# Attention inside one fused block: the batches of products one step later in each pair, and the exponentials two steps behind their minima

## The chip, the cores and the metric

The kernel is one program on one core of a Trainium2 chip. The metric is the device time of one launch in microseconds, given as the median of several runs. Lower is better.

## The reference, cut to what matters

The reference is one transformer block with modulated layer norms, on x of shape (2, 2048, 512) in float32: grouped attention (16 heads in 4 groups, head size 32) and then a routed feed-forward part (8 experts, 2 per token). Only the attention matters here:

```python
q = (x @ Wq.T).reshape(B, S, G, rep, D)         # B 2, S 2048, G 4, rep 4, D 32
k = (x @ Wk.T).reshape(B, S, G, D)
v = (x @ Wv.T).reshape(B, S, G, D)
dist = jnp.sqrt(jnp.maximum(i - j, 0))
bias = -slopes[:, None, None] * dist            # -inf where j > i
scores = jnp.einsum('bqgrd,bkgd->bgrqk', q, k) * scale + bias
attn = jax.nn.softmax(scores, axis=-1)
o = jnp.einsum('bgrqk,bkgd->bqgrd', attn, v).reshape(B, S, Hd)
```

## The kernel before, in words

The program has five stages one after the other: modulation and projections, attention, output projection and gate, routing, experts. The change is in the function `attention` alone.

Attention treats 8 units (2 batches by 4 groups of heads). The 2048 queries of a unit are 16 blocks of 128, and block 15-p is joined with block p into pair p, p from 0 to 7. Because the attention is causal, a pair always has 17 key blocks: 16-p of the big query block and p+1 of the small one. So there are 64 pairs, and each has 17 steps, one for each key block. All four heads of the group are done in each step.

For every pair the work of one head is cut into pieces, 12 for the four heads. Pieces 0, 2, 4 and 6 are the first 1024 keys of the big query block (one for each head), pieces 1, 3, 5 and 7 are the rest of its keys, 1024-128p columns, and pieces 8 to 11 are the small query block, 128(p+1) columns. The text writes S0 to S11, M0 to M11 and so on with the number of the piece, and T0 to T16 and so on with the number of the step:

- **S**, the scores of a piece (TensorE, line 721): one matmul, or two for more than 512 columns, into one of two PSUM buffers of two banks each, taken in turn. S of a piece therefore waits until M of the piece two before it has read the same buffer (line 718).
- **M**, the minimum of a piece (VectorE, line 620): it adds the distance bias, writes the sum to SBUF (`xs`) and leaves the row minimum in `mn` (the scores are kept with the sign turned round). A VectorE read of its accumulator follows it.
- **E**, the exponential (ScalarE, line 669) in place, with the row sum. The long ones E1, E3, E5 and E7 take both pieces of a head's big query block, E8 to E11 one small piece each. E waits for the M of its number.
- **T**, four transposes of 128x128, one for each head, of one key block of the exponentials (TensorE, line 746), into one of three PSUM banks in turn. At step 12 there follows **R**, two transposes of the widened reciprocals (line 769), which takes a bank in the same turn. So T or R waits until the bank's entry three before it has been copied out (line 744, 767). T0 also waits for the four long exponentials of its pair.
- **C**, the copy of a step's bank into one of ten slots of `pt`, by ScalarE (line 685) or VectorE (line 630) as the string `DRAINER` says: VectorE takes steps 2, 5, 8, 11, 14 and 16. A copy waits until the products of the step ten before it are done. ScalarE also copies R's bank (line 691, called **W** here), at step 13.
- **P**, the products of transposed probabilities and values (TensorE, line 758), 8 matmul records for a step. They are issued in batches of several steps, as `BATCHES` says.
- **N**, the normalisation of a pair's output (VectorE, line 643), at step 3 of the next pair, once all products of its pair are done.

TensorE works ahead: while the steps of a pair run, the S, M and E are those of the pair after it. `pieces_of(step)` spreads the 12 pieces over the 17 steps: S0 is at step 1, S1 at 2, S2 at 4, S3 at 5, S4 at 7, S5 at 8, S6 at 9, S7 at 11, S8 at 12, S9 at 14, S10 at 15 and S11 at 16. Each engine runs its own list in the order written out in the loops: TensorE in each step T, then (R), then S, then a batch if there is one; VectorE copy, minima, then N at step 3 and the reciprocals at step 6; ScalarE W at step 13, then the copy, and then the exponentials of the pieces of an earlier step. In the kernel before these are the pieces of one step earlier. No engine passes over a waiting instruction in its list.

In what follows, "pair p" is the pair whose T and P are running; its S, M and E belong to the next pair, so their widths are those of pair p+1 (of pair 0 when p is 7).

Of the kernel before, what the change touches and what calls it, by code (L numbers as in the profile page):

```python
# [451 lines left out]
BLOCKS = NB + 1  # L452
HALVES = 3 * REP
DRAINER = "AADAADAADAADAADAD"
BATCHES = {2: range(12, 17), 6: range(0, 4), 10: range(4, 8), 14: range(8, 12)}
SLOPES = ((2.0 ** (-8.0 / H)) ** np.arange(1, H + 1)).astype(np.float32)


# [21 lines left out]
def half_of(n):  # L480

    return (n // 2, n % 2) if n < 2 * REP else (n - 2 * REP, 2)


def number_of(r, h):
    return 2 * r + h if h < 2 else 2 * REP + r


def attention(nc, q_dram, k_dram, o_dram, dist, ident, v_all):
# [2 lines left out]
    pairs = [Pair(n) for n in range(PAIRS)]  # L492
    TR, PR, XR = 3, 10, 2
    LEAD = HALVES

    def pieces_by(step):

        return min(PAIRS * HALVES, (step + 1) * HALVES // BLOCKS + LEAD)

    def pieces_of(step):  # L500
        return range(pieces_by(step - 1), pieces_by(step))
# [10 lines left out]
    with ExitStack() as ctx:  # L512
# [33 lines left out]
        def bank(*entry):  # L546
            return tp[banks[entry] % TR]

        with nc.Block() as block:
# [55 lines left out]
            def _(dve):  # L605
# [40 lines left out]
                dve.wait_ge(const_in, 2 * 16)  # L646
                for hs in range(LEAD):
                    minimum(hs)
# [12 lines left out]
            @block.scalar  # L661
            def _(act):
                def exponential(n, small, r):
                    pair = pairs[n]
                    a, b = (pair.split * P, S + P) if small else (0, pair.split * P)
                    act.wait_ge(min_done, n * HALVES + number_of(r, 1 + small) + 1)
                    if r == 0 and not small and n >= 2:
                        act.wait_ge(rec_done, n - 1)
                    nc.scalar.activation(xs[:, n % XR, r, a:b], xs[:, n % XR, r, a:b], ACT.Exp, scale=-1.0,  # L669
                                         bias=mn[:, n % XR, r, 1 + small:2 + small],  # L670
                                         accum_out=sums[:, n % 2, small, r:r + 1]).then_inc(exp_done, 1)

                def after(pieces):
                    for hs in pieces:
                        n, k = divmod(hs, HALVES)
                        r, h = half_of(k)
                        if h:
                            exponential(n, h - 1, r)

                def copy(n, b):  # L680
                    s = n * BLOCKS + b
                    act.wait_ge(tr_done, s + 1)
                    if s >= PR:
                        act.wait_ge(pv_done, s - PR + 1)
                    nc.scalar.activation(pt[:, s % PR, :], bank(n, b)[:], ACT.Copy).then_inc(copied["A"], 1)  # L685

                def reciprocals(n):
                    act.wait_ge(rtr_done, n + 1)
                    if n >= 2:
                        act.wait_ge(o_done, n - 1)  # L690
                    nc.scalar.activation(rt[:, n % 2, :], bank(n, "sums")[:, 0:2 * P], ACT.Copy).then_inc(rt_done, 1)  # L691

                after(range(LEAD))
                for n in range(PAIRS):
                    for b in range(BLOCKS):
                        if b == 13:
                            reciprocals(n)
                        if DRAINER[b] == "A":
                            copy(n, b)
                        if n or b:  # L700
                            after(pieces_of(n * BLOCKS + b - 1))

            @block.tensor
            def _(pe):
                pe.wait_ge(const_in, 2 * 16)

                def scores(hs):
                    n, k = divmod(hs, HALVES)
                    r, h = half_of(k)
                    pair = pairs[n]  # L710
                    qb, a, b, _ = pair.part(h)
                    if k == 0:
                        if pair.pair == 0:
                            pe.wait_ge(k_in[pair.u % 2], (pair.u // 2 + 1) * 64)
                        if n % 2 == 0:
                            pe.wait_ge(q_in[pair.load % 2], (pair.load // 2 + 1) * 128)
                    if hs >= 2:
                        pe.wait_ge(min_done, hs - 1)
                    for c in range(a, b, WIDE):
                        e = min(b, c + WIDE)  # L720
                        last = nc.tensor.matmul(sp_ps[hs % 2][:, c - a:e - a],  # L721
                                                qp[:, pair.load % 2, r, h // 2, qb % 2 * P:(qb % 2 + 1) * P],
                                                kp[:, pair.u % 2, c:e], start=True, stop=True)
                    last.then_inc(qk_done, 1)

                def wait_copy(n, b):
                    s = n * BLOCKS + b
                    pe.wait_ge(copied[DRAINER[b]], drains[DRAINER[b]].index(s) + 1)

                def wait_bank(*entry):  # L730
                    if banks[entry] >= TR:
                        n, b = entries[banks[entry] - TR]
                        if b == "sums":
                            pe.wait_ge(rt_done, n + 1)
                        else:
                            wait_copy(n, b)

                def transposes(n, b):
                    pair = pairs[n]
                    if b == 0:  # L740
                        pe.wait_ge(exp_done, n * 2 * REP + REP)
                    if b == pair.split:
                        pe.wait_ge(exp_done, (n + 1) * 2 * REP)
                    wait_bank(n, b)
                    for r in range(REP):
                        last = nc.tensor.transpose(bank(n, b)[:, r * P:(r + 1) * P],  # L746
                                                   xs[:, n % XR, r, b * P:(b + 1) * P], idn[:])
                    last.then_inc(tr_done, 1)

                def products(n, b):  # L750
                    pair = pairs[n]
                    s = n * BLOCKS + b
                    small, c = pair.key_block(b)
                    wait_copy(n, b)
                    if b == 0 and n:
                        pe.wait_ge(o_done, n)
                    for r in range(REP):
                        last = nc.tensor.matmul(op[r * D:(r + 1) * D, small, :],  # L758
                                                v_all[:, pair.batch * NB + c, pair.group * D:(pair.group + 1) * D],
                                                pt[:, s % PR, r * P:(r + 1) * P], start=(c == 0),  # L760
                                                stop=(c == (pair.small if small else pair.big)),
                                                tile_position=(0, r * D))
                    last.then_inc(pv_done, 1)

                def reciprocals(n):
                    pe.wait_ge(recw_done, n + 1)
                    wait_bank(n, "sums")
                    for k in range(2):
                        last = nc.tensor.transpose(bank(n, "sums")[:, k * P:(k + 1) * P],
                                                   recw[:, n % 2, k * REP:(k + 1) * REP, :].rearrange("p r d -> p (r d)"),  # L770
                                                   idn[:])
                    last.then_inc(rtr_done, 1)

                for hs in range(LEAD):
                    scores(hs)
                for n in range(PAIRS):
                    for b in range(BLOCKS):
                        transposes(n, b)
                        if b == 12:
                            reciprocals(n)  # L780
                        for hs in pieces_of(n * BLOCKS + b):
                            scores(hs)
                        if b in BATCHES and (n or b > 2):
                            for k in BATCHES[b]:
                                products(n - (b == 2), k)
                for k in BATCHES[2]:
                    products(PAIRS - 1, k)


def mix_and_gate(nc, x, o_dram, wo_t, gate_w_t, gate_b, gate_bias, ident, rows_bc, top_v, top_i, out, h2_dram,  # L790
# [3 lines left out]
    RX, RH, RT, RO, RP = 8, 4, 2, 8, 4  # L794
    LEAD = SUP + RP - 1
    BODY = 2 * SUP
    with ExitStack() as ctx:
# [39 lines left out]
        with nc.Block() as block:  # L837
# [29 lines left out]
            def _(pe):  # L867
# [32 lines left out]
                def body(n, more):  # L900
                    for l in range(BODY):
                        transposes(n, l)
                        if l + LEAD < BODY:
                            project(n, l + LEAD)
# [751 lines left out]
```

## Time and profile before

| | us |
|---|---|
| median of 3 runs | 2140.16 (2138.67 to 2141.88) |
| the profiled execution, its own time | 2139.16 |
| its span in the profile | 2137.4 |
| attention, from T0 of the first pair to the end of its last products | 271 to 1420 of the span |

Over the whole span TensorE is busy 1909.9 us (89%), VectorE 1519.8 us (71%), ScalarE 1215.9 us (57%) and GpSimd 300.0 us (14%). The time of the profiled execution is 1.0 us under the median. A unit of eight pairs repeats almost exactly from the second unit on, so one unit is read in detail: the fourth, 704.05 to 848.10 us, whose pair 3 begins at 757.92, pair 4 at 775.36, pair 6 at 810.51 and pair 7 at 828.46.

### The profile page before, as it was taken

How to read it: one execution, taken by the hardware profiler on the slowest of the kernel's cores; microseconds unless marked ns; L12 is line 12 of the kernel's file. 1: busy time of each engine (PE TensorE's matmuls, PEld its weight loads, DVE VectorE, ACT ScalarE, POOL GpSimd, SP SyncE). 2: the span in 40 equal slices, each digit the busy share in tenths (PEclk: the TensorE clock that was granted, in tenths of full speed). 3: DMA queues.
4: the chain of work that ended last, by engine and by line, in shares of the span. 5: the costliest groups of instructions: out<-in, count | busy, mean ns of one | idle time of the engine just before them, and what ended most of it. 6: DMA issues, size and time to landing. Idle time of an engine off the chain costs nothing. (4 is left out here: it accounts for less than half of the span.)

```text
span 2137.4 us, 49163 instructions
## 1 busy us (share of the span) xinstructions
PE 1909.9 (89%) x17520; PEld 1369.9 (64%) x17521; DVE 1519.8 (71%) x3313; ACT 1215.9 (57%) x2287; POOL 300.0 (14%) x340
## 2 busy tenths in 40 slices
PE   3999699999999999999999999959994499999996
PEld 0555378778777787787777877745553355555553
DVE  3555278888888888888888888856775566666665
ACT  1222288888888888888888888840111522222221
POOL 0000000000000000000000000000000145554543
PEclk7999799999999999999999999989995599999998
DMA  7453512121121121211211211125676345555554
GB/s 267 144 163 124 141 26 68 29 68 30 46 50 47 29 69 29 51 46 44 53 47 30 58 39 31 27 71 188 215 233 220 82 73 97 90 93 91 95 91 60
DMA packets 119230, 184.64 MB, mean 86 GB/s; under 512 B 19468, under 2 KB 70668, under 8 KB 116248
## 3 DMA queue, kind: packets, MB, share of 16 engines
q1 hardware_dynamic: 78072, 97.48, 16.4%
q0 software_dynamic: 20224, 46.74, 11.7%
q10 hardware_dynamic: 20736, 37.76, 5.0%
q8 instruction: 126, 2.06, 0.4%
q14 instruction: 72, 0.59, 0.1%
HBM read 116.63 MB, written 65.30 MB: 85 GB/s over the span
## 5 line engine op out<-in xcount | busy, mean ns | idle before, releaser
L669 ACT ACTIVATE a_xs<-a_xs,a_mn 128x1664 f32<-128x1664 f32 (+15 forms) x512 | 614.4, 1202 | 96.9 <-DVE a_mn L620 95.4
L746 PE MATMUL a_t<-a_idn,a_xs 128*128 128x128 f32 x4352 | 633.0, 277 | 14.4 <-ACT a_rt L691 9.9
L620 DVE CUSTOM_DVE_ANT_0 a_xs<-a_s,a_dist 128x1024 f32<-128x1024 f32 (+7 forms) x512 | 503.7, 988 | 188.4 <-PE a_s L721 185.3
L746 PEld LDWEIGHTS a_t<-a_idn,a_xs 128*128 128x128 f32 x4352 | 497.1, 141 | 126.8 <-issue 32.3
L721 PE MATMUL a_s<-a_kp,a_qp 128*128 128x512 f32 (+3 forms) x1280 | 449.0, 416 | 51.5 <-DVE a_mn L620 32.7
L685 ACT ACTIVATE a_pt<-a_t 128x512 f32<-128x512 f32 x704 | 397.6, 588 | 80.8 <-PE a_t L746 80.0
L630 DVE COPY a_pt<-a_t 128x512 f32<-128x512 f32 x384 | 264.1, 688 | 43.1 <-PE a_t L746 42.8
L758 PE MATMUL a_o<-a_pt,v_all 128*32 128x128 f32 x8704 | 290.7, 275 | 0.0
L721 PEld LDWEIGHTS a_s<-a_kp,a_qp 128*128 128x128 f32 x1280 | 205.4, 193 | 78.7 <-DVE a_mn L620 59.3
L758 PEld LDWEIGHTS a_o<-a_pt,v_all 128*32 128x32 f32 x8704 | 221.9, 109 | 48.9 <-issue 37.1
L586 POOL COPY a_recw<-a_rec 128x256 f32<-128x256 f32 x64 | 25.6, 401 | 1312.0 <-DVE a_rec L636 1312.0
L620 DVE CUSTOM_DVE_ANT_0 a_xs<-a_s,a_dist,a_mn 128x1024 f32<-128x1024 f32 (+7 forms) x256 | 207.1, 809 | 1.1 <-PE a_s L721 1.0
L1386 PE MATMUL e_py<-w,e_hzt 128*128 x432 | 197.2, 592 | 0.7 <-ACT e_hzt L1424 0.7
L1368 PE MATMUL e_pz<-w,e_xtt 128*128 x576 | 183.7, 462 | 0.0
L1431 ACT ACTIVATE e_th<-e_z 128x352 f32<-128x352 f32 x72 | 35.7, 496 | 200.4 <-DVE e_z L1464 200.4
L880 PE MATMUL g_pp<-g_wo,g_ot 128*128 (+1 forms) x256 | 121.2, 622 | 30.6 <-DVE g_wo L924 23.6
L1520 POOL DMA_INDIRECT out<-e_ys,slot_row x72 | 115.1, 1598 | 207.1 <-DMA out<-e_ys,slot_row 175.6
L1386 PEld LDWEIGHTS e_py<-w,e_hzt 128*128 128x128 f32 x432 | 82.0, 190 | 84.8 <-issue 69.8
L1368 PEld LDWEIGHTS e_pz<-w,e_xtt 128*128 128x128 f32 x576 | 104.7, 192 | 46.3 <-issue 1.0
L1511 POOL DMA_INDIRECT e_xt<-h_dram,slot_token x72 | 90.5, 1257 | 296.0 <-PEq L1345 274.4
L422 PE MATMUL p_po<-p_ht,p_wq 128*128 128x512 f32 x256 | 117.6, 605 | 0.8 <-ACT p_ht L341 0.8
L1482 DVE SCALAR_TENSOR_TENSOR e_part<-e_yb,e_xt,rows_bc 128x512 f32<-128x512 f32 x144 | 102.0, 749 | 16.2 <-DVE e_yb L1476 16.2
(142 smaller groups left out, 1555.8 us busy)
## 6 DMA issues: line engine op xcount, KB each, us to landing
a_qp<-q_dram SPq DMA_DIRECT2D x256, 128.0 KB, 3.2
p_xt<-x SPq DMA_DIRECT2D x32, 256.0 KB, 3.2
q_dram<-p_hi ACTq DMA_DIRECT2D x32, 256.0 KB, 2.5
q_dram<-p_lo ACTq DMA_DIRECT2D x32, 256.0 KB, 2.8
a_kp<-k_dram SPq DMA_DIRECT2D x32, 256.0 KB, 5.6
o_dram<-a_os POOLq DMA_DIRECT2D x128, 64.0 KB, 1.8
g_ot<-o_dram SPq DMA_DIRECT2D x32, 256.0 KB, 3.9
g_xt<-x SPq DMA_DIRECT2D x32, 256.0 KB, 2.8
```

What stands on the lines that cost most here:

```text
L422: last = nc.tensor.matmul(po[bank][:], w, ht[:, u, c, :], start=(c == 0), stop=(c == C - 1))
L620: nc.vector.tensor_tensor_reduce(out=xs[:, n % XR, r, row:row + b - a], in0=sp_ps[hs % 2][:, 0:b - a], in1=dst[:, off + a:off + b], scale= ...
L630: nc.vector.tensor_copy(pt[:, s % PR, :], bank(n, b)[:]).then_inc(copied["D"], 1)
L669: nc.scalar.activation(xs[:, n % XR, r, a:b], xs[:, n % XR, r, a:b], ACT.Exp, scale=-1.0, bias=mn[:, n % XR, r, 1 + small:2 + small], accu ...
L685: nc.scalar.activation(pt[:, s % PR, :], bank(n, b)[:], ACT.Copy).then_inc(copied["A"], 1)
L721: last = nc.tensor.matmul(sp_ps[hs % 2][:, c - a:e - a], qp[:, pair.load % 2, r, h // 2, qb % 2 * P:(qb % 2 + 1) * P], kp[:, pair.u % 2, c ...
L746: last = nc.tensor.transpose(bank(n, b)[:, r * P:(r + 1) * P], xs[:, n % XR, r, b * P:(b + 1) * P], idn[:])
L758: last = nc.tensor.matmul(op[r * D:(r + 1) * D, small, :], v_all[:, pair.batch * NB + c, pair.group * D:(pair.group + 1) * D], pt[:, s % P ...
L880: last = nc.tensor.matmul(pp[l % RP][:], ot[:, l % RO, g, :], w, start=(g == 0), stop=(g == G - 1))
L1368: last = nc.tensor.matmul(pz[l % 2][:, 0:HF], xtt[:, l % 2, c, :], w1[:, c, bass.ds(e * HF, HF)], start=(c == 0), stop=(c == C - 1))
L1386: last = nc.tensor.matmul(py[l % 2][:], hzt[:, l % 2, c * P:(c + 1) * P], w2[:, c, bass.ds(e * DM, DM)], start=(c == 0), stop=(c == len(HC ...
L1520: pool.indirect_dma_start(out, bass.IndirectOffsetOnAxis(ap=slot_row[:, k:k + 1], axis=0), ys[:, k % RY, :], None, bounds_check=(NT + 1) * ...
```

## The change

The table of batches is moved by one step and its cuts by one step: before, steps 12 to 16 of the pair before are multiplied at step 2, and steps 0 to 3, 4 to 7 and 8 to 11 at steps 6, 10 and 14. Now steps 13 to 16 of the pair before are multiplied at step 3, and 0 to 4, 5 to 8 and 9 to 12 at steps 7, 11 and 15. The exponentials stand in ScalarE's list two steps after the step of their piece in place of one.

```diff
-BATCHES = {2: range(12, 17), 6: range(0, 4), 10: range(4, 8), 14: range(8, 12)}
+BATCHES = {3: range(13, 17), 7: range(0, 5), 11: range(5, 9), 15: range(9, 13)}
...
+    EXP_LAG = 2
...
-                        if n or b:
-                            after(pieces_of(n * BLOCKS + b - 1))
+                        if n or b >= EXP_LAG:
+                            after(pieces_of(n * BLOCKS + b - EXP_LAG))
...
-                        if b in BATCHES and (n or b > 2):
+                        if b in BATCHES and (n or b > 3):
                             for k in BATCHES[b]:
-                                products(n - (b == 2), k)
-                for k in BATCHES[2]:
+                                products(n - (b == 3), k)
+                for k in BATCHES[3]:
                     products(PAIRS - 1, k)
```

## Rows read from the trace of the kernel before

**Rows 1.** Busy time in a stretch: one unit of eight pairs.

```profile
core 0: us, PE busy (x) PEld busy (x) DVE busy (x) ACT busy (x) POOL busy (x), PEclk, DMA share, GB/s
...
704.05:848.10 144.05, 137.07 (x1811) 112.84 (x1810) 118.77 (x257) 124.79 (x225) 11.73 (x24) 1.00 0.18 46
```

**Rows 2.** Who waited for whom, same unit: total us, times, longest.

```profile
ACT a_xs L669 <- DVE a_mn L620: 9.5, 21, 0.7
...
PE a_s L721 <- DVE a_mn L620: 3.7, 10, 0.5
```

**Rows 3.** Timeline of TensorE, pair 3, steps 6 to 9: start, us, instruction.

```profile
763.33 0.60 PE L746 MATMUL a_t<-a_idn,a_xs 128*128 128x128 f32 x4
763.85 1.08 PE L758 MATMUL a_o<-a_pt,v_all 128*32 128x128 f32 x32
764.87 0.66 PE L746 MATMUL a_t<-a_idn,a_xs 128*128 128x128 f32 x4
765.28 0.71 PE L721 MATMUL a_s<-a_kp,a_qp 128*128 128x512 f32 x2
765.82 0.60 PE L746 MATMUL a_t<-a_idn,a_xs 128*128 128x128 f32 x4
766.18 0.48 PE L721 MATMUL a_s<-a_kp,a_qp 128*128 128x512 f32 x1
766.49 0.60 PE L746 MATMUL a_t<-a_idn,a_xs 128*128 128x128 f32 x4
767.49 0.73 PE L721 MATMUL a_s<-a_kp,a_qp 128*128 128x512 f32 x2 [0.40 <-DVE a_mn L620]
```

**Rows 4.** Timeline of TensorE, pair 6: a batch, T3 with T4, S2.

```profile
813.03 1.30 PE L758 MATMUL a_o<-a_pt,v_all 128*32 128x128 f32 x40
814.26 1.09 PE L746 MATMUL a_t<-a_idn,a_xs 128*128 128x128 f32 x8
815.11 0.71 PE L721 MATMUL a_s<-a_kp,a_qp 128*128 128x512 f32 x2
```

**Rows 5.** Timeline of VectorE, pair 3: M3, reciprocals, M4, C8, M5.

```profile
764.78 0.74 DVE L620 CUSTOM_DVE_ANT_0 a_xs<-a_s,a_dist,a_mn 128x512 f32<-128x512 f32 x1
...
765.45 0.20 DVE L636 RECIPROCAL a_rec<-a_sums 128x8 f32<-128x8 f32 x1
766.20 1.23 DVE L620 CUSTOM_DVE_ANT_0 a_xs<-a_s,a_dist 128x1024 f32<-128x1024 f32 x1 [0.55 <-PE a_s L721]
...
767.35 0.69 DVE L630 COPY a_pt<-a_t 128x512 f32<-128x512 f32 x1
767.96 0.74 DVE L620 CUSTOM_DVE_ANT_0 a_xs<-a_s,a_dist,a_mn 128x512 f32<-128x512 f32 x1
```

**Rows 6.** Groups by shape, VectorE, whole attention: count, busy us, mean ns, idle.

```profile
L620 DVE CUSTOM_DVE_ANT_0 a_xs<-a_s,a_dist,a_mn 128x1024 f32<-128x1024 f32 x28 | 35.8, 1278 | 0.0
...
L620 DVE CUSTOM_DVE_ANT_0 a_xs<-a_s,a_dist,a_mn 128x128 f32<-128x128 f32 x32 | 10.9, 342 | 0.0
```

**Rows 7.** Timeline of ScalarE, pair 4: C10 and C12.

```profile
787.59 0.58 ACT L685 ACTIVATE a_pt<-a_t 128x512 f32<-128x512 f32 x1
788.42 0.60 ACT L685 ACTIVATE a_pt<-a_t 128x512 f32<-128x512 f32 x1 [0.25 <-PE a_t L746]
```

**Rows 8.** Timeline of TensorE, pair 4: T12, R, S8.

```profile
787.78 0.60 PE L746 MATMUL a_t<-a_idn,a_xs 128*128 128x128 f32 x4
788.31 0.41 PE L769 MATMUL a_t<-a_idn,a_recw 128*128 128x128 f32 x2
788.47 0.59 PE L721 MATMUL a_s<-a_kp,a_qp 128*128 128x512 f32 x2
```

**Rows 9.** Timeline of ScalarE, pair 7: E7, C13, E8.

```profile
844.60 2.00 ACT L669 ACTIVATE a_xs<-a_xs,a_mn 128x2048 f32<-128x2048 f32 x1 [0.43 <-DVE a_mn L620]
...
846.86 0.59 ACT L685 ACTIVATE a_pt<-a_t 128x512 f32<-128x512 f32 x1
847.34 0.40 ACT L669 ACTIVATE a_xs<-a_xs,a_mn 128x128 f32<-128x128 f32 x1
```

**Rows 10.** Timeline of TensorE, pair 7: T15.

```profile
847.02 0.66 PE L746 MATMUL a_t<-a_idn,a_xs 128*128 128x128 f32 x4 [0.74 <-ACT a_rt L691]
```

## The prediction, made before the changed kernel ran

> **What bounds the kernel now.** I read the stretches first. In a unit of eight pairs (144.05 us) TensorE is busy 137.07 us, ScalarE 124.79, VectorE 118.77, at a granted clock of 1.00, that is 2.4 GHz [rows 1]. So attention looks bound by TensorE. But the ends of matmuls are modelled, so I went on to the timeline and counted from start to start. A step without a wait costs the same wherever it stands, and these are the intervals [rows 3]: T to S 0.36 (765.82 to 766.18), 0.41 when T follows a batch (764.87 to 765.28); S of 1024 columns to T 0.54, of 512 to T 0.31, so 0.057 for 128 columns and 0.14 at 128; T to a batch 0.52; a batch of four steps to T 1.02. A batch of five takes 1.23, and T to T 0.85-0.05-0.36 = 0.44 [rows 4]; a batch after T or S costs 0.52-0.44 = 0.08 more than a T would. R to S is 0.16 [rows 8]; T12 after a batch to R I take as 0.44+0.05.
>
> Tally of a pair in the new order, with pair 3's widths: four T-T 1.76, eight T-S 2.88, three T-S after a batch 1.23, T12-R 0.49, T3-batch 0.52, R-S8 0.16; S-T of S0, S2, S6 1.62, of S1, S3, S5 0.93, of S8, S9, S11 1.11; S-batch of S4, S7, S10 0.62+0.39+0.45; batches 3x1.02+1.23. That is 16.48 us. All pairs have the same number of columns, 17 blocks for each head, so a unit needs 131.8 us and the remaining 144.05-131.8 = 12.2 us are waits of TensorE.
>
> Where they stand: S6 in pair 3 starts 1.00 after T9 in place of 0.36, a wait of 0.64, and the releaser is a minimum [rows 3]. S4, S5, S6 come in three steps in a row with no batch among them, and S6 needs M4 off its buffer. M4 starts 0.92 after S4 (765.28 to 766.20 [rows 3, 5]) and S6 1.29 after M4 (767.49 [rows 3]): S6 cannot come earlier than 2.21 after S4, while TensorE gets there in 0.54+0.36+0.31+0.36 = 1.57. The other kind stands at steps 10, 12 and 15: ScalarE sits before a long E whose minimum is late (9.5 us in the unit [rows 2]) with the copies that TensorE needs queued behind it. In pair 7, T15 waits for W by 0.74 [rows 10], which stood behind the 2.00 us E7 [rows 9].
>
> **The change part by part.** Nothing is removed or added: the same products, copies, minima and exponentials, and no DMA is issued elsewhere except that N, and the store behind it, come after the step-3 batch. N was free to run before M2 and still is: the batch ends about 1.1 us after its start [rows 3], M2 can begin only 1.02+0.41+0.92 = 2.35 after it, and N's turn falls between. The ring of ten slots is no tighter: a copy needed its products at least three steps before (C5 the batch at 2), now also three (C6 at 3, C10 at 7). Key and query loads wait for scores, whose order is unchanged.
>
> *S6, gained.* The batch of five now lies between S4 and S5: from S4 to S6 TensorE needs 0.62+1.23+0.41+0.31+0.36 = 2.93, over 2.21. The wait goes.
>
> *ScalarE, gained.* C7 now stands before E3, C10 before E5, and W and C13 before E7, so T10, R and T15 no longer wait for a long E. A copy takes 0.48 to the next instruction (846.86 to 847.34 [rows 9]), it starts 0.64 after its T (787.78 to 788.42 [rows 7, 8]), and the bank is free for TensorE 0.72 after the copy starts (787.59 to 788.31 [rows 7, 8]).
>
> *New waits.* Five places remain; I walked each chain with the same intervals. Let s be S-T of the odd pieces: 0.54 at pair 7, 0.48 at pair 0, and 0.057 less for each pair on to 0.14 at pair 6.
>
> 1. S4 on M2. The batch that stood between (at step 6) is gone. S4 may start 2.21 after S2; TensorE needs 0.54+0.36+s+0.44+0.36 = 1.70+s. Waits for pairs 0 to 6: 0.03, 0.08, 0.14, 0.20, 0.26, 0.31, 0.37; pair 7 none. Sum 1.4.
> 2. S7 on M5. VectorE from S2: 0.92, M2 1.15 (766.20 to 767.35), C5 0.61, M3, reciprocals 0.20, M4 1.15, C8 0.61, M5 and 0.14 [rows 5], so 4.78+2m. M of 1024 is 1.28 to end [rows 6] and 0.07 less to the next instruction (0.74 against 0.67 [rows 5]), so m is 1.20 at pair 7 and falls 0.13 for each 128 columns [rows 6]. TensorE comes there S4+3.97+s. Waits: pair 7 0.43, pair 0 0.26, pair 1 0.05. Sum 0.7.
> 3. S1 of pair 7 on M11: its pieces S8 to S11, issued in pair 6, have 1024 columns. VectorE: 0.92+1.15+0.61+1.15+1.15+0.61+1.29 = 6.88 after S8; TensorE 6.54. Wait 0.3.
> 4. T14 on C12: at T12+0.69+0.72 = 1.41, TensorE 1.09 plus S8-T. Pairs 7, 0, 1, 2: 0.18, 0.12, 0.07, 0.01. Sum 0.4.
> 5. T1 of the next pair on C15, which now stands behind E7 and E8 back to back. E7+E8 is 2.40 in every pair (2.00+0.40 [rows 9]; one grows as the other shrinks). C15 frees its bank at T13+0.64+0.48+2.40+0.72 = 4.24; TensorE is there after 3.12 plus three S-T of the short pieces plus the wait of item 4. After pairs 7, 0, 1, 2, 3: 0.52, 0.41, 0.29, 0.18, 0.01. Sum 1.4. T0 on E7 is near it (T13+3.2 against 3.3 in pair 7) and takes no more.
>
> Together 4.3 us in a unit where 12.2 stood: 7.9 us saved, times eight 63. The last pair has no scores and no minima, so pair 7's saving (19.6-16.5-0.9, about 2.2) falls out once: 61 us.
>
> A sentence on headroom: by its busy row TensorE idles only 144.05-137.07 = 6.98 us in the unit, or 56 us in attention [rows 1], which is less than what I claim. The Trainium skill, "Perfetto Trace Analysis", section Identifying the Most-Contended Engine, says that matmul busy time is a poor measure of headroom because matmuls are pipelined, and prefers the busy share of weight loads. That is 112.84 of 144.05, 78% [rows 1], so the trace leaves room for more than 56 us. The same section tells one to optimise the engine of highest occupancy first, whose work this change leaves alone; taken by itself that would give no change.
>
> **The rivals.**
> *TensorE is the bound as its busy row says.* Then at most the 6.98 us in a unit can be had, and with the same new share (4.3 of 12.2 stays) 4.5 us: 36 us in all, 2103. For it: 95% busy. Against: the S6 gap of 1.00 where 0.36 stands elsewhere counts as only 0.40 idle. The section of the Trainium skill named above speaks against it as well. 0.10.
>
> *All waits go.* At 131.8 us for a unit VectorE and ScalarE still have 13 and 7 us to spare [rows 1], and if the chains of items 1 to 5 are shorter than I hold, 12.2x8 = 98 us go: 2042. Against: items 1 and 5 are sums of measured intervals. 0.08.
>
> *The waits are moved, not removed.* ScalarE's list as a whole, 124.79 us [rows 1], and its coupling to T could set the pace: 2140. (The rule on occupancy in that section of the Trainium skill would give the same.) For it: a copy held late holds the T, which holds the next copy. Against: in the new order no copy but C12, C15 and C0, C1 waits behind an exponential. 0.04.
>
> *Slower: C15 behind E7 and E8.* If C13 starts not 0.64 after T13 but late, because E5, C12 and W are late, T1 of every pair waits by as much. The place is T1; it decides from (12.2-4.3)/8 = 1.0 us for each pair on, and at 1.5 us the unit loses 12-7.9 = 4.1 us, 33 us in all: 2173. For it: ScalarE has 95% of the new pace to fill (15.6 of 16.5). Against: E5 of pair 7, the longest, ends near T10+3.2, and C12 may start at T10+0.44+0.36+0.62+1.02+0.69 = 3.1. 0.06.
>
> **How the numbers follow.** The likeliest, at 0.72, is the sum: the profiled execution took 2139.16, less 61 is 2078; the runs' median is 1.0 higher, which I leave inside the rounding. Its own range is half as much again of the new waits on either side (4.3x8/2 = 17) and some for prices that may shift, 2058 to 2100. The whole range reaches from there toward the first two rivals, 2052 to 2106; all waits gone (2042) and the two last rivals lie outside, 0.18 with what they hold. A measurement can tell about 0.2%, 4 us. Faster: 0.72+0.10+0.08 = 0.90; same 0.04; slower 0.06.
>
> **What would show it.** In the new trace: S6 follows T9 by 0.36 and S4 takes the wait, growing from pair 0 to 6; T10, R and T15 with no wait for ScalarE; T1 of pairs 0 to 3 waiting for a ScalarE copy by 0.2 to 0.5; ScalarE's wait for minima far under 9.5 in a unit. Pairs of 17.4 (7 and 0), 17.1 (1), 16.9 (2, 3) and 16.8 (4 to 6) in place of 17.4 to 19.6. The prediction is wrong if T1 waits over 1 us in most pairs, or if N holds M2 and with it S4, or if the granted clock leaves 1.00.

## The result and the profile after

The changed kernel takes 2074.99 us (median of four runs, 2073.47 to 2077.77) against 2139.41 us before (four runs): 64.4 us less, a ratio of 0.9699 with a 95% interval of 0.9682 to 0.9716. The profiled execution took 2075.65 us, 63.5 less than that of before. The forecast was 2078.

Line numbers past the new constant grow by one. These are stretches of the same unit as in [rows 1] (busy us of each engine with its instructions, then TensorE's granted clock, the DMA share, GB/s): pairs 0, 4 and 7, then all eight.

```profile
680.30:697.54 17.24, 17.03 (x229) 14.17 (x229) 14.54 (x32) 15.46 (x29) 1.47 (x3) 1.00 0.03 9
748.29:765.06 16.77, 16.75 (x229) 14.18 (x228) 14.69 (x33) 15.60 (x29) 1.47 (x3) 1.00 0.03 10
798.81:816.10 17.29, 17.23 (x228) 14.02 (x226) 15.53 (x34) 16.75 (x26) 1.47 (x3) 1.00 0.30 71
680.30:816.10 135.80, 135.17 (x1811) 112.65 (x1810) 117.61 (x256) 125.26 (x225) 11.74 (x24) 1.00 0.19 48
```

The unit fell from 144.05 to 135.80 us with the same counts of instructions on TensorE and ScalarE and the clock still at 1.00. Eight times 8.25 us is 66; the last pair of all, which has no scores, gains almost nothing, which takes about 2 off. Attention takes 1084.8 us in place of 1148.8, and the rest of the program 989.1 in place of 988.5. So the whole gain lies in attention's steady pace. TensorE's busy row fell by 1.9 us although its work is the same: its modelled busy time contains waiting. (It reads 135.17 us where the tally of the prediction needs 131.8.)

Who waited for whom in that unit (total us, times, longest), where [rows 2] had 9.5 and 3.7. The first line is of the kernel before, the others are of the changed kernel; PEld is TensorE's weight loads:

```profile
PEld a_s L721 <- DVE a_mn L620: 6.5, 11, 0.8
```

```profile
PEld a_s L722 <- DVE a_mn L621: 1.6, 6, 0.3
...
PE a_t L747 <- ACT a_pt L686: 0.2, 1, 0.2
ACT a_xs L670 <- DVE a_mn L621: 0.2, 1, 0.2
```

ScalarE hardly waits for minima any more, and no wait of S for a minimum is left in the rows of the matmuls; 1.6 us of it is left in those of the weight loads. The timeline of TensorE in pair 4 of that unit, steps 6 to 9, answers to [rows 3]:

```profile
753.36 1.03 PE L747 MATMUL a_t<-a_idn,a_xs 128*128 128x128 f32 x8
754.42 0.73 PE L722 MATMUL a_s<-a_kp,a_qp 128*128 128x512 f32 x2
755.08 1.30 PE L759 MATMUL a_o<-a_pt,v_all 128*32 128x128 f32 x40
756.31 0.66 PE L747 MATMUL a_t<-a_idn,a_xs 128*128 128x128 f32 x4
756.72 0.42 PE L722 MATMUL a_s<-a_kp,a_qp 128*128 128x384 f32 x1
756.98 0.60 PE L747 MATMUL a_t<-a_idn,a_xs 128*128 128x128 f32 x4
757.34 0.71 PE L722 MATMUL a_s<-a_kp,a_qp 128*128 128x512 f32 x2
```

S6 follows T9 by 0.36 us (756.98 to 757.34), where it was 1.05 in this pair before and 1.00 in pair 3 of [rows 3]: the wait is gone. S4 follows T6 and T7 by 1.06, where 0.44+0.36 = 0.80 would do: the new wait of 0.26, as worked out for pair 4. The matmul's row calls none of it idle, because T7's modelled end covers it; the starts show it, and so does the row of the weight load for S4:

```profile
754.41 0.30 PEld L722 LDWEIGHTS a_s<-a_kp,a_qp 128*128 128x128 f32 x2 [0.26 <-DVE a_mn L621]
```

Another place of the gain is S1 behind T2, which waits for M11 in pairs 4 to 7. Pair 7 before, then after:

```profile
829.84 0.62 PE L746 MATMUL a_t<-a_idn,a_xs 128*128 128x128 f32 x4
830.95 0.74 PE L721 MATMUL a_s<-a_kp,a_qp 128*128 128x512 f32 x2 [0.48 <-DVE a_mn L620]
```

```profile
800.15 0.60 PE L747 MATMUL a_t<-a_idn,a_xs 128*128 128x128 f32 x4
800.78 0.73 PE L722 MATMUL a_s<-a_kp,a_qp 128*128 128x512 f32 x2
```

T2 to S1 took 1.11 in place of 0.36 and now takes 0.63. Over the pairs S1's waits fall from 1.85 us in a unit (0.15, 0.36, 0.58 and 0.75 in pairs 4 to 7) to 0.28.

The longest single new wait is that of T1 of pair 0 on C15 behind E7 and E8 of pair 7. ScalarE, then TensorE:

```profile
813.46 0.61 ACT L686 ACTIVATE a_pt<-a_t 128x512 f32<-128x512 f32 x1
813.94 2.01 ACT L670 ACTIVATE a_xs<-a_xs,a_mn 128x2048 f32<-128x2048 f32 x1
...
815.93 0.40 ACT L670 ACTIVATE a_xs<-a_xs,a_mn 128x128 f32<-128x128 f32 x1
...
816.32 0.59 ACT L686 ACTIVATE a_pt<-a_t 128x512 f32<-128x512 f32 x1
```

```profile
816.10 0.66 PE L747 MATMUL a_t<-a_idn,a_xs 128*128 128x128 f32 x4
816.96 0.66 PE L747 MATMUL a_t<-a_idn,a_xs 128*128 128x128 f32 x4 [0.21 <-ACT a_pt L686]
```

T0 to T1 takes 0.86 in place of 0.44, a wait of 0.42. C15 (816.32) lets T1 go 0.64 us after its start.

### The profile page after: what moved, and what is told of

The parts are those of the page before. It is cut to its first block and busy times, and to the rows that moved or that the text cites. A ratio compares the mean times of both kernels' runs of the same rounds, so it can differ in the third digit from the quotient of the medians.

```text
span 2073.9 us, 49163 instructions
## 1 busy us (share of the span) xinstructions
PE 1895.8 (91%) x17520; PEld 1366.2 (66%) x17521; DVE 1510.5 (73%) x3313; ACT 1219.2 (59%) x2287; POOL 301.5 (15%) x340
## 3 DMA queue, kind: packets, MB, share of 16 engines
q1 hardware_dynamic: 78072, 97.48, 16.9%
## 5 line engine op out<-in xcount | busy, mean ns | idle before, releaser
L621 DVE CUSTOM_DVE_ANT_0 a_xs<-a_s,a_dist 128x1024 f32<-128x1024 f32 (+7 forms) x512 | 497.7, 982 | 118.2 <-PE a_s L722 115.7
L686 ACT ACTIVATE a_pt<-a_t 128x512 f32<-128x512 f32 x704 | 409.0, 595 | 83.9 <-PE a_t L747 78.8
```

Of the source, the lines that this page charges most:

```text
L621: nc.vector.tensor_tensor_reduce(out=xs[:, n % XR, r, row:row + b - a], in0=sp_ps[hs % 2][:, 0:b - a], in1=dst[:, off + a:off + b], scale= ...
```

## The experiments

The theory: TensorE lost 12 us in a unit at places where one engine's list put something long ahead of what TensorE needed next, and the two parts of the change clear different places. The main rival: the parts add up, each with its own share. In all experiments the stretch shown is the unit of pairs 24 to 31, and a place's wait is an interval from start to start less the same interval where nothing is waited for.

**The batches alone.**

```diff
-    EXP_LAG = 2
+    EXP_LAG = 1
```

> The batches at 3, 7, 11 and 15 alone, exponentials one step behind as before. My theory: the two parts need each other. S6's wait goes, but ScalarE still runs each long E ahead of the copies that TensorE needs, and the batch that used to stand between S9 and T15 and to hide W now stands behind S10, so T15's wait for W grows to about 1 us in most pairs and T10's to 0.4 to 0.7 in pairs 7, 0 and 1: about 11.5 us of waits in a unit against 12.2, so 2125 to 2142, nearly no gain. Rival (the parts add up, each with its own share): S6's 4.9 us in a unit less S4's new 1.4 are saved, some 28 us, so about 2111.

Measured: 2177.90 us, ratio 1.0190 (1.0175 to 1.0206). That is 38.6 us slower than before; neither expectation held. The unit, then TensorE's waits for ScalarE in the whole span:

```profile
719.70:868.78 149.08, 136.29 (x1811) 112.10 (x1810) 119.80 (x256) 126.17 (x224) 11.74 (x24) 1.00 0.17 44
```

```profile
PE a_t L747 <- ACT a_rt L692: 47.9, 63, 1.2
PE a_t L747 <- ACT a_pt L686: 46.0, 64, 1.2
```

The first row is T15 on W: from start to start 1.38 us in pair 7, 1.21, 1.20, 1.02, 0.93, 0.78, 0.56 and 0.34 in pairs 0 to 6, 7.4 in a unit, near the 1 us in most pairs that was expected. T10's waits, expected in three pairs, did not come; R waits 1.5 us in a unit. The second row is a place that I had left out: T7 on C4, once in each pair, 7.2 us in a unit. Pair 4, ScalarE and then TensorE:

```profile
799.70 1.47 ACT L670 ACTIVATE a_xs<-a_xs,a_mn 128x1408 f32<-128x1408 f32 x1 [0.87 <-DVE a_mn L621]
...
801.17 1.06 ACT L686 ACTIVATE a_pt<-a_t 128x512 f32<-128x512 f32 x2
```

```profile
800.64 0.60 PE L747 MATMUL a_t<-a_idn,a_xs 128*128 128x128 f32 x4
801.80 0.66 PE L747 MATMUL a_t<-a_idn,a_xs 128*128 128x128 f32 x4 [0.56 <-ACT a_pt L686]
```

E1 waits for M1 and runs 1.47 us, C4 stands behind it, and T7 waits: T6 to T7 takes 1.16 in place of 0.44. In the kernel before, the batch at step 6 stood between T6 and T7 and hid this. The batches had been hiding ScalarE's late copies as well as dividing the scores.

**The lag alone.**

The batches and their guards are put back, the lag stays:

```diff
-BATCHES = {3: range(13, 17), 7: range(0, 5), 11: range(5, 9), 15: range(9, 13)}
+BATCHES = {2: range(12, 17), 6: range(0, 4), 10: range(4, 8), 14: range(8, 12)}
...
```

> The exponentials two steps behind alone, batches at 2, 6, 10 and 14 as before. My theory: T10, R and T15 stop waiting, S6's 4.9 us and S2's 1.9 us in a unit stay, and T14 and T1 take 0.4 and 1.4: 8.6 us against 12.2, so 28 us saved, 2111. With the run of the batches alone that leaves over 25 us that only both together give. Rival (the parts add up): with 28 us for the batches, 36 us would be left for this one, 2103. Rival (the lag does nothing by itself, since ScalarE is not the bound): 2139.

Measured: 2109.41 us, ratio 0.9868 (0.9853 to 0.9883), 29.9 us saved. What is left of waits on TensorE in the whole span:

```profile
PE a_s L722 <- DVE a_mn L621: 33.1, 85, 1.2
...
PE a_t L747 <- ACT a_pt L686: 1.5, 7, 0.2
```

The waits of S6 (4.9 us in a unit) and S1 (1.85) for minima stand, and those for ScalarE are almost gone from these rows, as the theory says (by the starts T1 and T14 wait 1.3 us in a unit). S1 is the piece of step 2; where the expectation has S2, the wait is S1's. Batches alone +38.6, lag alone -29.9, both together -64.4: the parts don't add up, and the two together give 73 us more than their sum.

**The batch on the other side of S4, same step.**

```diff
+                        if b == 7:
+                            for k in BATCHES[b]:
+                                products(n, k)
                         for hs in pieces_of(n * BLOCKS + b):
                             scores(hs)
-                        if b in BATCHES and (n or b > 3):
+                        if b in BATCHES and b != 7 and (n or b > 3):
```

> The changed kernel with the batch of step 7 ahead of S4 in place of behind it, same step. My theory: what counts is that the batch lies between S4 and S6. S4's waits (1.4 us in a unit) go, S6's come back at 0.4 to 0.8 in every pair, 4.9 in a unit, S7's 0.35 go: 3.1 us more in a unit, so about 2100. Rival (it is the number of steps between batch and copies, or the lag, that pays): unchanged at 2075.

Measured: 2108.64 us, ratio 0.9866 (0.9851 to 0.9881), 34 us slower than the changed kernel. Pair 4, TensorE:

```profile
769.06 1.30 PE L759 MATMUL a_o<-a_pt,v_all 128*32 128x128 f32 x40
770.28 0.73 PE L722 MATMUL a_s<-a_kp,a_qp 128*128 128x512 f32 x2
770.86 0.60 PE L747 MATMUL a_t<-a_idn,a_xs 128*128 128x128 f32 x4
771.21 0.42 PE L722 MATMUL a_s<-a_kp,a_qp 128*128 128x384 f32 x1
771.47 0.60 PE L747 MATMUL a_t<-a_idn,a_xs 128*128 128x128 f32 x4
772.52 0.73 PE L722 MATMUL a_s<-a_kp,a_qp 128*128 128x512 f32 x2 [0.45 <-DVE a_mn L621]
```

S6's wait is back, 1.05 for 0.36, and S4's is gone; over the pairs S6 waits 4.9 us in a unit, as expected. The time came out 9 us over the expectation: S7's wait grew to 1.0 us in a unit (0.45 in pair 7, 0.31 in pair 0) where I had let it vanish, since M5 follows a later M4. The place of this batch between S4 and S6 is shown to be worth 34 of the 64 us. S1's wait stays at 0.28 here and is 1.85 with the lag alone, so it does not hang on the place of this batch. By the lists it is the batch now between S10 and S11 that clears it, but none of the other three was moved by itself, so that is not shown.

**One exponential at a time back to one step.** ScalarE's loop takes a lag for each step of a piece (the default is `EXP_LAG`):

```diff
-                        if n or b >= EXP_LAG:
-                            after(pieces_of(n * BLOCKS + b - EXP_LAG))
+                        for back in (4, 3, 2, 1):
+                            step = n * BLOCKS + b - back
+                            if step >= 0 and LAGS.get(step % BLOCKS, EXP_LAG) == back:
+                                after(pieces_of(step))
```

E1 early is `LAGS = {2: 1}`, E7 early `{11: 1}`, E3 and E5 early `{5: 1, 8: 1}`.

> The changed kernel with E1 alone one step behind (at step 3, ahead of C4). My theory: TensorE passes from T6 to T7 with no batch between, C4 is behind the long E1, and T7 waits as in the run of the batches alone, 7.2 us in a unit, in place of S4's 1.4 and some of S7's 0.35: about 5.5 us more in a unit, 2075+43 = 2118. Rival (no single exponential matters, the list as a whole is too full): about a quarter of the 103 us between the batches alone and the changed kernel, 2100.

> The changed kernel with E7 alone one step behind (at step 12, ahead of W and C13). My theory: T15 waits for W as in the run of the batches alone, 7.4 us in a unit, and T1's 0.9 go: 6.5 more, 2075+51 = 2126. Rival (the list as a whole): 2100.

> The changed kernel with E3 and E5 one step behind (ahead of C7 and of C10). My theory: behind T9 and T10 stand the batch of step 7 and the wait for minima, so the copies are late only in the pairs with long E: T10 0.7, 0.6, 0.4, 0.2 in pairs 7, 0, 1, 2 and R up to 0.5; 2 to 3 us in a unit, 2091 to 2099. Rival (the list as a whole): half of the 103 us, 2126.

Measured: E1 early 2123.22 us (ratio 0.9932, 0.9915 to 0.9949), E7 early 2131.48 (0.9966, 0.9953 to 0.9979), E3 and E5 early 2086.41 (0.9756, 0.9741 to 0.9771): 48, 56 and 11 us over the changed kernel. TensorE's waits for ScalarE in the whole span, in the same order (lines 687, 693 and 750 are 686, 692 and 747 of the changed kernel):

```profile
PE a_t L750 <- ACT a_pt L687: 52.7, 71, 1.4
```

```profile
PE a_t L750 <- ACT a_rt L693: 56.8, 63, 1.6
```

```profile
PE a_t L750 <- ACT a_pt L687: 9.5, 31, 0.5
```

The place decides: E1 makes T7 wait in every pair (7.8 us in a unit by the starts), E7 makes T15 wait for W (8.6), and E3 and E5 cost only the pairs with long exponentials. The rival of a list too full as a whole, which gave 2100, 2100 and 2126, falls; all the more as the lag moves no work from or to ScalarE. E1 and E7 each cost 5 us more than expected, with 7.2 and 7.4 taken for those two waits. The 11 us were less than expected: T10's waits came as 0.67, 0.48, 0.30 and 0.11, R's only to 0.11, and S7's waits went.

**Three steps behind.** `EXP_LAG = 3`, and then `LAGS = {16: 4}` beside it.

> The changed kernel with the exponentials three steps behind. My theory: C15 then stands right behind E7 and ahead of E8, so T1's waits for ScalarE (0.43, 0.30 and 0.19 us after pairs 7, 0 and 1 in the changed kernel) shrink to 0.1 or none: 0.8 us less in a unit, 6 us less in all, 2069. Rival: the first transposes of a pair or C3, behind E10 and E11, become late, and the time is 2075 or more.

> The exponentials three steps behind, E11 four, so that C3 stands ahead of E11. My theory: the one new wait that three steps brought, T6 on C3 behind E10 and E11 (0.47 us in pair 6), goes, 0.5 us in a unit, 4 us in all: about 2064. Rival: C4, now right behind E11, becomes late for T7 and takes the gain back: 2068 or more.

Measured: 2068.29 us (ratio 0.9669, 0.9656 to 0.9682; runs from 2066.11 to 2068.81) and 2066.04 (0.9666, 0.9651 to 0.9681). Their units:

```profile
677.10:812.04 134.94, 134.55 (x1811) 112.71 (x1810) 117.60 (x256) 125.23 (x225) 11.76 (x24) 1.00 0.20 49
```

```profile
676.50:811.45 134.95, 134.53 (x1810) 112.63 (x1810) 117.61 (x256) 125.34 (x225) 11.74 (x24) 1.00 0.19 49
```

With three steps C15 stands ahead of E8 and T1's waits go; 0.86 us less in a unit make 6.9, and 6.7 were measured. So this version beats both kernels. The second step gave nothing: the unit is the same to 0.01 us. T6's wait on C3 in pair 6 (0.47) turned into one of T7 on C4 (0.52), as its rival said; the median lies between the 2064 of the theory and the rival's 2068, and the runs of the two versions overlap (up to 2071.64 here), so the 2 us between the medians show nothing.

## Why the prediction was right, point by point

- *S6, gained:* right, with the mechanism shown by moving one batch past one score: its 4.9 us in a unit went and came back with that batch.
- *S1, gained:* a place that the prediction did not name. Its 12.2 us were put down to S6 and to ScalarE; 1.85 of them were S1's waits for M11, of which it gave only the 0.3 that stay. The tally from start to start held them all the same.
- *ScalarE, gained:* right. ScalarE's wait for minima fell from 9.5 to 0.2 us in a unit, and by the starts T10, R and T15, which waited 1.0, 2.35 and 1.6 us in a unit, no longer wait; they do not with the lag alone either, but for 0.2 at T10. That C4 too must stand ahead of its long exponential, E1, is missing from its list. That this and the batches depend on each other so strongly was not in the prediction, which costed only the two together; the runs of the parts showed it.
- *New waits:* worked out 4.3 us in a unit, found 135.80-131.8 = 4.0. This agreement is in part luck: by their starts the five places come to 3.3 (S4 1.4, S7 0.4, S1 0.3, T14 0.3, T1 0.9, for 1.4, 0.7, 0.3, 0.4 and 1.4), and the other 0.7 is not placed. (The tally's terms as printed add to 16.45 for a pair, not 16.48; by that the 4.0 would be 4.2.) S4 in pairs 1 to 6: 0.09, 0.15, 0.21, 0.27, 0.32, 0.36 against 0.08 to 0.37. T1: 0.43, 0.30, 0.19 and none, against 0.52, 0.41, 0.29 and 0.18; I had taken 0.72 from a copy to its bank's next transpose, which is what R takes; for T here it is 0.64. S7 in pairs 7 and 0: 0.27 and 0.07 against 0.43 and 0.26. Part of that is the reciprocals, which I put in with their duration of 0.20; to the next instruction they take 0.11, as pair 7 on VectorE shows:

```profile
807.18 0.20 DVE L637 RECIPROCAL a_rec<-a_sums 128x8 f32<-128x8 f32 x1
807.29 1.17 DVE L621 CUSTOM_DVE_ANT_0 a_xs<-a_s,a_dist 128x1024 f32<-128x1024 f32 x1
```

- *Pairs:* 17.24, 17.02, 16.96, 16.77, 16.77, 16.82, 16.93 and 17.29 us for pairs 0 to 7, against 17.4, 17.1, 16.9, 16.9, 16.8, 16.8, 16.8 and 17.4.
- *TensorE bound as its busy row says:* refuted, 64 us came where that row left 56. The Trainium skill's rule in "Perfetto Trace Analysis", section Identifying the Most-Contended Engine, that matmul busy time is a poor measure of headroom, agrees with this trace: the row fell from 137.07 to 135.17 us for the same work. The reason that it gives, that pipelined matmuls look smaller in the trace, is not what shows here: the row stands above what the work needs.
- *All waits go*, 2042, and *the waits are moved*, 2140: neither came. New waits of 3.3 to 4.0 us in a unit stand where 12.2 stood.
- *Slower, C15 behind E7 and E8:* the place was right and its price 0.9 us in a unit, in three pairs; C13 starts 0.63 to 0.68 after T13 in every pair, so the late C13 that this rival needed did not come. With three steps the wait is gone.

## What to carry to other kernels

Where every engine runs a written list, read TensorE's timeline from start to start and compare an interval with the same interval elsewhere: idle marks of matmuls miss what modelled ends cover. For each wait, walk the other engine's list from the event that starts the chain; a handful of start-to-start prices gave each new wait to within 0.2 us. And when a filler (here a batch of products) is moved, ask what it was hiding where it stood: moved alone it cost 39 us, and with the copies put ahead of the long exponentials the two together gained 64.

## What was not expected of the hardware

TensorE's busy time, as the profile has it, is not a constant of the work: 137.07 us in a unit before, 136.29 with the batches alone, 135.17 after and 134.55 with three steps, for the same instructions at the same granted clock of 1.00.
